# Two graph layers over a 4096 x 4096 adjacency matrix on one core: block (1,2) multiplied inside stage 2, panel 2's row-sum chain one add later, and (5,5)'s low part first in stage 6

## The chip, the core and the metric

The kernel runs on one core of one Trainium2 chip. The metric is device microseconds of that core, the median of three runs; the kernel before takes 476.42 us.

## What is computed

The inputs are x (4096 x 128), a dense array adj (4096 x 4096), two 128 x 128 weight matrices, their biases, and beta (4096). With LN for a layer norm over 128 features without gain, the reference is:

```
A_hat = adj + I
d     = rsqrt(rowsum(A_hat))
x1    = LN(x + (d * A_hat * d) @ x @ W0.T + b0)
s     = 1 / (rowsum(adj) + beta)
out   = LN(x1 + (s * (adj @ x1 + beta * x1)) @ W1 + b1)
```

Everything is float32. The first layer needs the row sums of all of adj before its last terms can be scaled; the second needs all of x1, so adj is read twice but for the blocks that are still on the chip.

## The kernel before

adj is cut into 8 x 8 blocks of 512 x 512 (1 MB each; on the chip 128 partitions x 2048). Block (J, I) holds the columns of panel J for the rows of panel I; `u` followed by J and I in the tables at the file's head is its product in layer 0, `l` the same in layer 1, `s` a sum over a block on TensorE, `r` the row sums of a panel. The program is a list of stages 0 to 7 (stages 0 to 3 from EARLY_ORDER, 4 to 6 by a rule, 7 from STAGE_7) and then the flow (LATE_ORDER and the rest of layer 1). Stage t loads the eight blocks of row panel t and sums them:

- In stages 0 and 1, and for half of stage 2, TensorE sums blocks (sum_block, four matmuls with a column of ones, L892), ScalarE copies the bank (L441) and TensorE makes four row-sum columns (row_sums, L917). `p2` in stage 2 is TensorE's sum over what VectorE has added up in `work` (sum_part).
- In stages 3 to 6 VectorE adds the blocks into `work` (add_block, L584), folds the result (fold, L599 and L602), and TensorE makes the row sums from it (L917).

When row sums of panel t-1 are there, VectorE runs the chain of that panel during stage t: save_rowsum (L609, L617, L618), a power on GpSimd, scale_features (L629 and, from panel 4 on, the split L640 and L641). CHAIN_AT says at which load of stage t the two steps stand in VectorE's program.

A block is multiplied in one of two ways. "Whole" (block_whole, L859): four float32 matmuls of 128 x 512, which the profile shows as eight. "Split" (block_split, L875 to L877): ScalarE rounds each half of the block to hi_a (L431), VectorE subtracts for the low part (lo_use, L591), and TensorE makes twelve faster matmuls. In stage 6 the blocks (5,5), (5,4), (5,2), (5,0), (4,6) and (5,6) are split, and (0,6), (1,6), (5,3), (5,1), (2,6), (3,6) whole. TensorE's order there is u06 u16 u55 u54 u53 u52 u51 u50 u26 u36 u46 r6 u56.

Row panel 7 isn't summed from its blocks: it is loaded once more as eight chunks c0 to c7 of 1 MB, which ScalarE sums (sum_chunk, L436). CHUNKS_IN places their loads, two in stage 4, two in stage 5, four in stage 6. A chunk's sum stands in ScalarE's program ahead of the first block whose position is at least that of the chunk's load plus ROWS_BEHIND.

All loads are issued in order by one queue (SyncE, L360). A load that takes a slot over waits until the slot's block has been used (L353, L355) and added. So an add on VectorE, a product on TensorE or a chunk sum on ScalarE releases the next load. place_blocks works out slots and waits from the orders above. There are 12 slots `blocks`, and early ones (staging, late_y, early) that other tensors take over later. ScalarE's rounding keeps at most six halves ahead of TensorE (NHI).

In VectorE's loop over the loads of a stage, one pending low part (two halves) follows each add, in TensorE's order of use, once its block is there and the chain is through; after the last load comes the fold.

Of the kernel before, what the change touches and what calls it, by code (L numbers as in the profile page):

```python
# [14 lines left out]
FROM_ROWS = 7  # L15
# [7 lines left out]
WHOLE = 4  # L23
# [3 lines left out]
LAST = NP - 1  # L27


CHAIN_AT = {1: (1, 1), 2: (1, 1), 3: (1, 1), 4: (3, 3), 5: (1, 2), 6: (1, 2)}  # L30
ROWS_BEHIND = 5
SPLIT_AHEAD, LATE_Y_AHEAD = 3, 6
DIAGONAL_AHEAD, BETA_AHEAD = 2, 6
COPY_OUT = 2
# [21 lines left out]
EARLY_ORDER = [  # L56
# [4 lines left out]
]  # L61
STAGE_7 = "u07 u17 u66 u65 u27 u64 u63 u37 u62 u60"

# [50 lines left out]
def transfers(stages, flow):  # L114

    use_of = {(u.J, u.I): u for u in [u for st in stages for u in st] + flow if u.layer == 0}
    out = []
    for t in range(FROM_ROWS):
        row = [Load(J, t, J, None if (J, t) in AGAIN else use_of[(J, t)]) for J in range(NP)]
        again = [Load(t - 1, I, None, use_of[(t - 1, I)]) for I in range(t - 1, -1, -1) if (t - 1, I) in AGAIN]  # L120
        out.append(row[:2] + again + row[2:])
    chunks = [Load(None, I, chunk=c) for I in range(FROM_ROWS, NP) for c in range(2 * T)]
    for t, count in CHUNKS_IN.items():
        for n in range(count):
            out[t].insert(len(out[t]) - 2 * n, chunks.pop(0))
    assert not chunks
    here = {(l.J, l.I) for row in out for l in row if l.use}
    late = [u for st in stages[FROM_ROWS:] for u in st] + flow
    out.append([Load(u.J, u.I, None, u) for u in late if u.layer == 1 or (u.J, u.I) not in here])
    return out  # L130
# [11 lines left out]
def read_for_degrees(l):  # L142

    if l.degree_pos < ADDED[l.I]:
        return {"degrees": degree_count(l.I, l.degree_pos)}
    return {"summed": summed_count(l.I, l.degree_pos)}


def place_blocks():

    program, flow = sequence()
    stages = [[u for u in items if isinstance(u, Use)] for items in program]
    load_stages = transfers(stages, flow)
    uses = [u for st in stages for u in st] + flow
    whole = split = 0
# [57 lines left out]
def two_gnn_layers(nc, x, adj, rows, w0t, b0, w1, b1, beta, out):  # L213
# [7 lines left out]
    with ctx:  # L221
# [70 lines left out]
        def slot_of(n):  # L292
            if n < SLOTS:
                return blocks[:, n, :]
            n -= SLOTS
            if n < STAGING_SLOTS:
                return staging_blocks[:, n, :]
            n -= STAGING_SLOTS
            return late_y_blocks[:, n, :] if n < LATE_Y_SLOTS else early_blocks[:, n - LATE_Y_SLOTS, :]

        def low_of(n):
            return low_blocks[:, n, :] if n < SLOTS else low_early[:, n - (SLOTS + STAGING_SLOTS + LATE_Y_SLOTS), :]
# [4 lines left out]
        def diagonal(slot):  # L307

            b = slot_of(slot)
            return bass.AP(b.tensor, b.offset, [b.ap[0], [B + P, T], [1, P]])  # L310
# [106 lines left out]
        def _(act):  # L417
# [15 lines left out]
            def sum_chunk(l):  # L433

                act.wait_ge(block_in[l.slot], l.arrived)
                nc.scalar.activation(slot_of(l.slot), slot_of(l.slot), ACT.Copy,  # L436
                                     accum_out=chunk_sum[:, l.I - FROM_ROWS, l.chunk % 2, l.chunk // 2:l.chunk // 2 + 1]).then_inc(chunks_done, 1)
# [72 lines left out]
            for u in [u for st in stages for u in st]:  # L510
                while chunks and u.position >= chunks[0].position + ROWS_BEHIND:
                    sum_chunk(chunks.pop(0))
# [3 lines left out]
            for n, u in enumerate(flow):  # L516
                while chunks and u.position >= chunks[0].position + ROWS_BEHIND:
                    sum_chunk(chunks.pop(0))
# [31 lines left out]
        def _(vec):  # L550
# [8 lines left out]
            def degree(l):  # L559

                if l.degree_pos < ADDED[l.I]:
                    add_block(l)
                if l.degree_pos == max(l.I, 1):
                    own = load_stages[0][0] if l.I == 0 else l
                    for name, count in read_for_degrees(l).items():
                        vec.wait_ge(degrees if name == "degrees" else summed, count)
                    vec.wait_ge(ident_done, 1)
                    vec.wait_ge(block_in[own.slot], own.arrived)
                    nc.vector.tensor_tensor(diagonal(own.slot), diagonal(own.slot), ident_wide, ALU.add).then_inc(diagonal_ready, 1)

            def add_block(l):
                if l.degree_pos == 0:
                    return
                vec.wait_ge(block_in[l.slot], l.arrived)
                if l.degree_pos == 1:
                    vec.wait_ge(folded, sum(ADDED[r] == NP for r in range(l.I)))
                    vec.wait_ge(part_summed, sum(0 < ADDED[r] < NP for r in range(l.I)))
                    other = load_stages[l.I][0]
                    vec.wait_ge(block_in[other.slot], other.arrived)
                    first = slot_of(other.slot)  # L580
                else:
                    vec.wait_ge(degrees, degree_count(l.I, l.degree_pos) - 1)
                    first = part
                nc.vector.tensor_tensor(part, first, slot_of(l.slot), ALU.add).then_inc(degrees, 1)  # L584

            def lo_use(u, h):

                half = 2 * u.index + h
                vec.wait_ge(hi_ready, half + 1)
                here = slice(h * HALF, (h + 1) * HALF)  # L590
                nc.vector.tensor_tensor(low_of(u.load.slot)[:, here], slot_of(u.load.slot)[:, here],  # L591
                                        hi_a[:, half % NHI, :].bitcast(f32), ALU.subtract).then_inc(lo_ready, 1)

            def fold(t):

                if t in SUMMED:
                    return
                vec.wait_ge(degrees, degree_count(t, NP - 1))
                link(nc.vector.tensor_tensor(part[:, 0:2 * B], part[:, 0:2 * B], part[:, 2 * B:4 * B], ALU.add))  # L599
                if t >= 1:  # L600
                    vec.wait_ge(rowsum_ready, t)
                nc.vector.tensor_tensor(fold_f[:, :], part[:, 0:B], part[:, B:2 * B], ALU.add).then_inc(folded, 1)  # L602
# [146 lines left out]
            for t in range(FROM_ROWS):  # L749
                pending = [u for u in stages[t] if not u.whole]  # L750
                chain = list(zip(CHAIN_AT[t], (save_rowsum, scale_features))) if t >= 1 else []
                needs_y = [u.position for u in stages[t] if u.J == t - 1][:1]
                for n, l in enumerate(load_stages[t]):


                    while chain and (n >= chain[0][0] or l.position > needs_y[0]):
                        chain.pop(0)[1](t - 1)

                    while pending and pending[0].position < l.position:
                        u = pending.pop(0)  # L760
                        lo_use(u, 0)
                        lo_use(u, 1)
                    if l.degree_pos is not None:
                        degree(l)
                        if pending and not chain and pending[0].load.number <= l.number:
                            u = pending.pop(0)
                            lo_use(u, 0)
                            lo_use(u, 1)
                fold(t)
                for u in pending:  # L770
                    lo_use(u, 0)
                    lo_use(u, 1)
# [220 lines left out]
```

## Time and profile before

| | us |
|---|---|
| three runs, median (lowest to highest) | 476.42 (473.76 to 481.33) |
| the profiled execution, its own time | 474.81 |
| its span, first to last instruction | 473.0 |
| TensorE busy | 439.5 (93%) |
| VectorE busy | 357.9 (76%) |
| ScalarE busy | 239.1 (51%) |
| data read and written | 161.43 MB, mean 341 GB/s |

The profiled execution lasts 1.8 us longer than its span. Times in the profile are counted from the span's start. A matmul group "x8" of L859 is one whole block; "x12" of L875 to L877 together is one split block.

### The profile page before, as it was taken

How to read it: one execution, taken by the hardware profiler on the slowest of the kernel's cores; microseconds unless marked ns; L12 is line 12 of the kernel's file. 1: busy time of each engine (PE TensorE's matmuls, PEld its weight loads, DVE VectorE, ACT ScalarE, POOL GpSimd, SP SyncE). 2: the span in 40 equal slices, each digit the busy share in tenths (PEclk: the TensorE clock that was granted, in tenths of full speed). 3: DMA queues.
4: the chain of work that ended last, by engine and by line, in shares of the span. 5: the costliest groups of instructions: out<-in, count | busy, mean ns of one | idle time of the engine just before them, and what ended most of it. 6: DMA issues, size and time to landing. Idle time of an engine off the chain costs nothing.

```text
span 473.0 us, 4941 instructions
## 1 busy us (share of the span) xinstructions
PE 439.5 (93%) x1724; PEld 285.4 (60%) x1724; DVE 357.9 (76%) x546; ACT 239.1 (51%) x314; POOL 39.2 (8%) x46
## 2 busy tenths in 40 slices
PE   4688999999999968999999999899999999999994
PEld 0022434443465544657786677678788888888873
DVE  0020437979699595979667879899999998999793
ACT  1000000003427026735457678868979788888871
POOL 1010101010200200011001110100011010101011
PEclk9559599999999989999999999999999999999999
DMA  8999999899994999999877877899999999997001
GB/s 338 418 417 418 421 420 419 325 427 391 423 411 155 386 422 381 398 422 422 362 256 290 323 283 292 339 335 353 364 379 374 398 362 406 359 412 279 22 1 45
DMA packets 24648, 161.43 MB, mean 341 GB/s; under 512 B 2864, under 2 KB 3376, under 8 KB 5552
## 3 DMA queue, kind: packets, MB, share of 16 engines
q1 hardware_dynamic: 23472, 159.15, 84.5%
q10 hardware_dynamic: 1152, 1.97, 1.1%
q8 instruction: 14, 0.23, 0.2%
q14 instruction: 10, 0.08, 0.0%
HBM read 159.01 MB, written 2.10 MB: 341 GB/s over the span
## 4 chain that ended last, share of the span: by engine, by line
PE 65%; DMA 13%; DVE 11%; SPq 5%; issue 3%; ACT 2%; POOL 0%; DVEq 0%; ACTq 0%; POOLq 0%
PE bank L859 21%; PE bank L875 13%; PE bank L877 13%; PE bank L876 13%; DMA blocks<-adj_in 7%; DVE low_blocks L591 5%; DMA blocks<-rows_in 5%; SPq L360 3%; DVE work L584 3%; PE bank L929 2%; PE bank L892 1%; PE bank L917 1%; ACT hi_a L431 1%; DVE low_early L591 1%; SPq L375 0%
## 5 line engine op out<-in xcount | busy, mean ns | idle before, releaser
L591 DVE TENSOR_TENSOR low_blocks<-blocks,hi_a 128x1024 fp32r<-128x1024 f32 x164 | 194.9, 1216 | 21.3 <-ACT hi_a L431 21.0
L431 ACT ACTIVATE hi_a<-blocks 128x1024 fp32r<-128x1024 f32 x164 | 164.5, 1051 | 37.9 <-PE bank L877 32.3
L875 PE MATMUL bank<-hi_a,hi_x 128*128 128x512 f32 x256 | 103.1, 403 | 2.3 <-DVE low_blocks L591 2.3
L876 PE MATMUL bank<-low_blocks,hi_x 128*128 128x512 f32 x256 | 99.7, 390 | 0.0
L877 PE MATMUL bank<-hi_a,lo_x 128*128 128x512 f32 x256 | 99.7, 390 | 0.0
L859 PE MATMUL bank<-blocks,scaled 128*128 128x512 f32 x200 | 91.1, 610 | 0.0
L859 PEld LDWEIGHTS bank<-blocks,scaled 128*128 128x128 f32 x200 | 38.8, 196 | 45.9 <-issue 45.2
L584 DVE TENSOR_TENSOR work<-work,blocks 128x2048 f32<-128x2048 f32 x23 | 52.6, 2288 | 7.2 <-DMA blocks<-adj_in 6.5
L875 PEld LDWEIGHTS bank<-hi_a,hi_x 128*128 128x128 f32 x256 | 48.1, 188 | 16.4 <-DVE low_blocks L591 5.9
L876 PEld LDWEIGHTS bank<-low_blocks,hi_x 128*128 128x128 f32 x256 | 48.1, 188 | 10.1 <-issue 1.0
L877 PEld LDWEIGHTS bank<-hi_a,lo_x 128*128 128x128 f32 x256 | 48.1, 188 | 10.1
L875 PE MATMUL bank<-hi_a,hi_y 128*128 128x512 f32 x92 | 40.7, 443 | 6.5 <-DVE low_blocks L591 4.7
L408 POOL TENSOR_TENSOR rstd<-vareps,neg_half 128x4 f32<-128x4 f32 x15 | 21.8, 1456 | 222.6 <-DVE vareps L689 222.6
L609 DVE COPY rowsum<-bank 128x4 f32<-128x4 f32 x7 | 1.1, 161 | 47.9 <-PE bank L917 47.9
L877 PE MATMUL bank<-hi_a,lo_y 128*128 128x512 f32 x92 | 36.5, 397 | 0.0
L441 ACT ACTIVATE fold_f<-bank 128x512 f32<-128x512 f32 x3 | 1.8, 597 | 66.6 <-PE bank L892 66.6
L876 PE MATMUL bank<-low_blocks,hi_y 128*128 128x512 f32 x72 | 28.8, 400 | 0.0
L875 PEld LDWEIGHTS bank<-hi_a,hi_y 128*128 128x128 f32 x92 | 17.7, 193 | 14.2 <-issue 10.9
L401 POOL TENSOR_TENSOR power<-clamped,neg_half 128x4 f32<-128x4 f32 x8 | 9.0, 1123 | 196.7 <-DVE clamped L618 196.7
L859 PE MATMUL bank<-blocks,kept_y 128*128 128x512 f32 x56 | 25.2, 592 | 0.0
L436 ACT ACTIVATE blocks<-blocks 128x2048 f32<-128x2048 f32 x5 | 9.6, 1917 | 30.1 <-DMA blocks<-rows_in 30.1
L452 ACT ACTIVATE work<-bank 128x512 f32<-128x512 f32 x15 | 9.0, 599 | 29.7 <-PE bank L877 21.8
(101 smaller groups left out, 381.5 us busy)
## 6 DMA issues: line engine op xcount, KB each, us to landing
blocks<-adj_in SPq DMA_DIRECT2D x120, 1024.0 KB, 5.7
early_blocks<-adj_in SPq DMA_DIRECT2D x12, 1024.0 KB, 16.3
staging_blocks<-adj_in SPq DMA_DIRECT2D x5, 1024.0 KB, 10.9
blocks<-rows_in SPq DMA_DIRECT2D x5, 1024.0 KB, 7.4
late_y_blocks<-adj_in SPq DMA_DIRECT2D x4, 1024.0 KB, 6.2
feat<-x_in SPq DMA_DIRECT2D x8, 256.0 KB, 13.1
out<-work ACTq DMA_DIRECT2D x7, 256.0 KB, 3.4
late_y_blocks<-rows_in SPq DMA_DIRECT2D x1, 1024.0 KB, 15.7
```

Of the source, the lines that this page charges most:

```text
L360: sync.dma_start(slot_of(l.slot), source).then_inc(block_in[l.slot], 16)
L401: nc.gpsimd.tensor_tensor(power[:, :], clamped[:, :], neg_half[:, :], ALU.pow).then_inc(pool_step, 1)
L408: nc.gpsimd.tensor_tensor(rstd[:, :], vareps[:, :], neg_half[:, :], ALU.pow).then_inc(rstd_ready, 1)
L431: nc.scalar.activation(hi_a[:, half % NHI, :], slot_of(u.load.slot)[:, h * HALF:(h + 1) * HALF], ACT.Copy).then_inc(hi_ready, 1)
L436: nc.scalar.activation(slot_of(l.slot), slot_of(l.slot), ACT.Copy, accum_out=chunk_sum[:, l.I - FROM_ROWS, l.chunk % 2, l.chunk // 2:l.chu ...
L584: nc.vector.tensor_tensor(part, first, slot_of(l.slot), ALU.add).then_inc(degrees, 1)
L591: nc.vector.tensor_tensor(low_of(u.load.slot)[:, here], slot_of(u.load.slot)[:, here], hi_a[:, half % NHI, :].bitcast(f32), ALU.subtract). ...
L859: last = nc.tensor.matmul(bank[u.I][:, :], y[:, k * F:(k + 1) * F], slot_of(u.load.slot)[:, k * B:(k + 1) * B], start=opens(u.I), stop=u.c ...
L875: nc.tensor.matmul(dst[:, :], hf, ha, start=start and kk == 0, stop=False)
L876: nc.tensor.matmul(dst[:, :], hf, la, start=False, stop=False)
L877: last = nc.tensor.matmul(dst[:, :], lf, ha, start=False, stop=done)
L929: last = nc.tensor.matmul(dst[:, k * F:(k + 1) * F], agg[:, e % 2, k * P:(k + 1) * P], weights[:, :], start=True, stop=True)
```

## The change

```diff
-CHAIN_AT = {1: (1, 1), 2: (1, 1), 3: (1, 1), 4: (3, 3), 5: (1, 2), 6: (1, 2)}
-ROWS_BEHIND = 5
+CHAIN_AT = {1: (1, 1), 2: (1, 1), 3: (2, 2), 4: (3, 3), 5: (1, 2), 6: (1, 2)}
+ROWS_BEHIND = 6
...
-    "u02 u11 u10 s42 s52 s62 p2 s72 r2",
-    "u12 u03 u13 u22 u21 u20 u23 r3",
+    "u02 u11 u10 s42 s52 u12 s62 p2 s72 r2",
+    "u03 u13 u22 u21 u20 u23 r3",
...
-        out.append(row[:2] + again + row[2:])
+        first = 2 if t <= WHOLE + 1 else 4
+        out.append(row[:first] + again + row[first:])
...
                     if l.degree_pos is not None:
+                        if t == FROM_ROWS - 1 and n == 2:
+                            for u in pending[:1]:
+                                lo_use(u, 0)
+                                lo_use(u, 1)
+                            pending = pending[1:]
                         degree(l)
```

Five edits: u12 moves from the head of stage 3 into stage 2, between the sums of (5,2) and (6,2). The chain of panel 2 stands at the third load of stage 3, not the second. In stage 6 (t = 6 alone) the loads of (2,6) and (3,6) go ahead of the second loads of (5,1) and (5,0). There (5,5)'s low part is made ahead of the add of (2,6), so that each later low part moves up by one add. Chunk sums stand one block later in ScalarE's program.

TensorE at the end of stage 2 (u02, u11, u10, then the sums; L917 is r2; the last row begins stage 3), before:

```order
L859 MATMUL bank<-blocks,scaled 128x512 x8
L859 MATMUL bank<-late_y_blocks,scaled 128x512 x4
L892 MATMUL bank<-early_blocks,ones 32x512 x8
L892 MATMUL bank<-staging_blocks,ones 32x512 x4
L892 MATMUL bank<-work,ones 32x512 x4
L892 MATMUL bank<-early_blocks,ones 32x512 x4
L917 MATMUL bank<-picks,fold_f 128x1 x4
L859 MATMUL bank<-blocks,scaled 128x512 x20
```

and in the changed kernel (its line numbers are one to six higher):

```order
L865 MATMUL bank<-blocks,scaled 128x512 x8
L865 MATMUL bank<-late_y_blocks,scaled 128x512 x4
L898 MATMUL bank<-early_blocks,ones 32x512 x8
L865 MATMUL bank<-blocks,scaled 128x512 x4
L898 MATMUL bank<-staging_blocks,ones 32x512 x4
L898 MATMUL bank<-work,ones 32x512 x4
L898 MATMUL bank<-early_blocks,ones 32x512 x4
L923 MATMUL bank<-picks,fold_f 128x1 x4
L865 MATMUL bank<-blocks,scaled 128x512 x16
```

The four matmuls of u12 now stand ahead of the sum of (6,2), of p2 (the sum over `work`) and of r2.

VectorE between stages 2 and 3 (the last add of stage 2, the chain of panel 2, the first add of stage 3), before:

```order
L584 TENSOR_TENSOR work<-work,blocks 128x2048
L609 COPY rowsum<-bank 128x4
L617 TENSOR_SCALAR positive<-rowsum 128x4
L618 TENSOR_SCALAR clamped<-rowsum 128x4
L629 TENSOR_SCALAR scaled<-feat,dinv 128x128 x4
L650 TENSOR_TENSOR feat<-feat,b_sb 128x512
L584 TENSOR_TENSOR work<-blocks 128x2048
```

and in the changed kernel:

```order
L585 TENSOR_TENSOR work<-work,blocks 128x2048
L585 TENSOR_TENSOR work<-blocks 128x2048
L610 COPY rowsum<-bank 128x4
L618 TENSOR_SCALAR positive<-rowsum 128x4
L619 TENSOR_SCALAR clamped<-rowsum 128x4
L630 TENSOR_SCALAR scaled<-feat,dinv 128x128 x4
L651 TENSOR_TENSOR feat<-feat,b_sb 128x512
```

One add of stage 3, that of (0,3) and (1,3), moved ahead of the chain; the next add still follows it.

VectorE in stage 6, from the low part of (5,2) to the fold (the pairs of low parts are those of (5,2), (5,0), (4,6), (5,6); the adds those of (5,6), (6,6), (7,6)), before:

```order
L591 TENSOR_TENSOR low_early<-early_blocks,hi_a 128x1024 x2
L584 TENSOR_TENSOR work<-work,blocks 128x2048
L591 TENSOR_TENSOR low_early<-early_blocks,hi_a 128x1024 x2
L584 TENSOR_TENSOR work<-work,blocks 128x2048
L569 TENSOR_TENSOR blocks<-blocks,ident 128x4x128
L591 TENSOR_TENSOR low_blocks<-blocks,hi_a 128x1024 x2
L584 TENSOR_TENSOR work<-work,blocks 128x2048
L591 TENSOR_TENSOR low_blocks<-blocks,hi_a 128x1024 x2
L599 TENSOR_TENSOR work<-work 128x1024
L602 TENSOR_TENSOR fold_f<-work 128x512
```

and in the changed kernel (the adds are those of (4,6), (5,6), (6,6), (7,6)):

```order
L592 TENSOR_TENSOR low_early<-early_blocks,hi_a 128x1024 x2
L585 TENSOR_TENSOR work<-work,blocks 128x2048
L592 TENSOR_TENSOR low_blocks<-blocks,hi_a 128x1024 x2
L585 TENSOR_TENSOR work<-work,blocks 128x2048
L592 TENSOR_TENSOR low_blocks<-blocks,hi_a 128x1024 x2
L585 TENSOR_TENSOR work<-work,blocks 128x2048
L570 TENSOR_TENSOR blocks<-blocks,ident 128x4x128
L592 TENSOR_TENSOR low_blocks<-blocks,hi_a 128x1024 x2
L585 TENSOR_TENSOR work<-work,blocks 128x2048
L600 TENSOR_TENSOR work<-work 128x1024
L603 TENSOR_TENSOR fold_f<-work 128x512
```

Behind the low part of (4,6) (third pair from the top) there now stand the add of (6,6), its diagonal (L570), the last pair and the add of (7,6), where before there were the add of (7,6) and the last pair.

## Rows read from the trace of the kernel before

**Rows 1.** The longest waits of TensorE from 51 to 200 us: total, times, longest

```profile
PE bank L875 <- DVE low_blocks L591: 4.7, 2, 4.3
PE bank L875 <- DVE low_early L591: 1.8, 1, 1.8
```

**Rows 2.** Waits of TensorE from 200 us to the end

```profile
PE bank L875 <- DVE low_blocks L591: 2.3, 3, 1.6
```

**Rows 3.** Windows: busy (x) of PE, PEld, DVE, ACT, POOL, clock, DMA share, GB/s

```profile
50.00:58.00 8.00, 8.00 (x16) 4.39 (x17) 4.38 (x10) 0.00 (x0) 1.21 (x2) 0.51 1.01 420
...
170.00:174.00 4.00, 3.75 (x10) 2.99 (x11) 4.00 (x4) 0.00 (x0) 0.00 (x0) 0.57 1.01 422
...
189.00:191.00 2.00, 1.93 (x9) 1.62 (x10) 2.00 (x2) 1.31 (x1) 0.00 (x0) 1.00 0.92 336
...
155.00:180.00 25.00, 20.72 (x67) 12.94 (x67) 18.22 (x20) 4.13 (x5) 3.28 (x2) 0.93 0.99 410
```

**Rows 4.** The chain that ended last, 71 to 154 us: start, us, what

```profile
71.55 24.14 PE bank L859 x56
...
117.27 10.38 DMA blocks<-adj_in
...
153.15 0.33 SPq L360
```

**Rows 5.** TensorE's timeline around r2: start, us, what, and the idle before it

```profile
68.68 1.04 PE L892 MATMUL bank<-early_blocks,ones 128*32 128x512 f32 x8
70.50 1.05 PE L917 MATMUL bank<-picks,fold_f 128*128 128x1 f32 x8 [0.78 <-ACT fold_f L441]
```

**Rows 6.** VectorE's timeline, stages 3 to 5

```profile
71.59 0.16 DVE L609 COPY rowsum<-bank 128x4 f32<-128x4 f32 x1 [8.39 <-PE bank L917]
...
75.26 2.29 DVE L584 TENSOR_TENSOR work<-blocks 128x2048 f32<-128x2048 f32 x1
77.66 2.29 DVE L584 TENSOR_TENSOR work<-work,blocks 128x2048 f32<-128x2048 f32 x1
...
95.58 2.29 DVE L584 TENSOR_TENSOR work<-blocks,late_y_blocks 128x2048 f32<-128x2048 f32 x1 [1.14 <-DMA late_y_blocks<-adj_in]
```

**Rows 7.** The load queue's timeline

```profile
90.09 0.33 SPq L360 DMA_DIRECT2D late_y_blocks<-adj_in  x1
```

**Rows 8.** VectorE's timeline, stage 6

```profile
166.68 2.29 DVE L584 TENSOR_TENSOR work<-work,blocks 128x2048 f32<-128x2048 f32 x1 [4.26 <-DMA blocks<-adj_in]
...
187.69 2.36 DVE L591 TENSOR_TENSOR low_early<-early_blocks,hi_a 128x1024 fp32r<-128x1024 f32 x2 [5.31 <-ACT hi_a L431]
189.97 2.28 DVE L584 TENSOR_TENSOR work<-work,blocks 128x2048 f32<-128x2048 f32 x1
...
192.90 2.35 DVE L591 TENSOR_TENSOR low_blocks<-blocks,hi_a 128x1024 fp32r<-128x1024 f32 x2
195.17 2.29 DVE L584 TENSOR_TENSOR work<-work,blocks 128x2048 f32<-128x2048 f32 x1
...
199.64 1.22 DVE L599 TENSOR_TENSOR work<-work 128x1024 f32<-128x1024 f32 x1
```

**Rows 9.** ScalarE's timeline, stage 6 (L436 sums c7, then c4; L431 rounds)

```profile
174.81 1.92 ACT L436 ACTIVATE blocks<-blocks 128x2048 f32<-128x2048 f32 x1 [21.55 <-DMA blocks<-rows_in]
...
189.69 1.93 ACT L436 ACTIVATE blocks<-blocks 128x2048 f32<-128x2048 f32 x1 [1.08 <-DMA blocks<-rows_in]
...
191.60 5.78 ACT L431 ACTIVATE hi_a<-blocks 128x1024 fp32r<-128x1024 f32 x6
```

**Rows 10.** TensorE's timeline, stage 6: u06 and u16; u52's first matmul; u51; r6

```profile
158.94 7.03 PE L859 MATMUL bank<-blocks,scaled 128*128 128x512 f32 x16
...
180.56 0.79 PE L875 MATMUL bank<-hi_a,hi_y 128*128 128x512 f32 x1
...
183.70 3.59 PE L859 MATMUL bank<-early_blocks,kept_y 128*128 128x512 f32 x8
...
201.64 1.05 PE L917 MATMUL bank<-ones,fold_f 128*128 128x1 f32 x8
```

## The prediction

> **What bounds the kernel now.** I read the page's busy shares first: TensorE is busy for 439.5 of 473.0 us, so a time can change only by what TensorE waits for, and by the clock it has. Then its waits in two stretches. From 200 us to the end it waits 2.3 us in all [rows 2]; from 51 to 200 us the two largest kinds make 6.5 us [rows 1], nearly all of it in stage 6: 4.3 us for a low part, ahead of u55, and 1.8 us for the low part of (5,0). Since TensorE hardly waits behind 200 us, the program's end moves with the moment at which TensorE gets past the last gate of stage 6, which is r6, at 201.64 [rows 10].
>
> Then the windows. In the 4 us behind the 4.3 us wait the granted clock is 0.57, so some 3.4 us are at 1.2 GHz and not at 2.4; behind the 1.8 us wait it is 1.00 [rows 3]. A long wait costs about 1.7 us more than itself, a short one nothing.
>
> Last I read VectorE, ScalarE and the loads. In stage 6 VectorE waits twice: 4.26 us for a block's arrival (the load of (2,6)), then 5.31 us for ScalarE's rounding of (5,0) [rows 8]. ScalarE sat idle 21.55 us for chunk c7 and then rounded (5,2) right behind it; it takes c4 in at 189.69 and only then rounds (4,6), from 191.60 on [rows 9]. The DMA engines are 0.99 busy from 155 to 180 us [rows 3]: everything in stage 6 from the load of (1,6) on arrives as fast as it can. What set that train off is an add of stage 5: it ends at 153.13, and the load queue, which had stood, goes on at 153.15 [rows 4].
>
> **Stages 2 and 3: u12 and the chain.** TensorE has no wait between s52 and s72 that u12 could fill; it is busy up to the 0.78 us ahead of r2 [rows 5]. So u12 lengthens nothing and shortens nothing on TensorE, but what stands behind it comes later by one whole block: 24.14 us for seven blocks [rows 4], 3.44 us each. r2 goes from 70.50 to 73.94, and VectorE's copy of the row sums from 71.59 to 75.03.
>
> VectorE had waited 8.39 us for it [rows 6], and now makes one add meanwhile. That add writes `work`, so it must wait for p2's read of it: s72, right behind p2, begins at 68.68 [rows 5], now at 72.1; the add (2.29) is through at 74.4, before 75.03. It costs nothing, and spares what stood behind the chain. Chain and first step took 75.26 - 71.59 = 3.67 us [rows 6], so the second add begins at 75.03 + 3.67 = 78.70, where it was 77.66. Result: VectorE is 1.04 us later. The title's "two adds" are one here, since the second load of the stage makes the first add.
>
> Does this reach the end? The add of stage 3 that ends at 90.06 releases the load at 90.09 [rows 7], and the first add of stage 4 waits for just that load, at 95.58, idle 1.14 [rows 6]. Stage 4's adds run back to back, and the last one releases the loads of stage 5, of which the one at 117.27 ends a wait of VectorE 10.38 us later [rows 4]. From there VectorE alternates adds and low parts without a wait up to 153.13. Each link is a wait for the link before it, so I pass the whole 1.04 us on. Bounds: 0, if some link has slack that I don't see, and 3.44, if the chunk of time by which r2 is late went through undiminished (the loads that s62 and s72 release are 3.44 us late too; by their bytes the transfers in flight last until about 73.3, just long enough).
>
> The other edits in stages 4 and 5 come to nothing: with ROWS_BEHIND at 6 the sum of c2 goes behind the rounding of (4,5), and both lie in ScalarE's idle time.
>
> **Stage 6: what is won.** In the times of before, without the 1.04. The load of (2,6) goes out two loads earlier. A block of 1.05 MB takes 2.56 us at 410 GB/s [rows 3], so it lands about 5 us earlier than at 166.68, near 161.5. VectorE is through with what precedes it at 166.68 - 4.26 = 162.42 [rows 8] and isn't held. It makes (5,5)'s low part up to 164.7. TensorE ends u06 and u16 at 158.94 + 7.03 = 165.97 [rows 10] and goes straight on: the 4.3 us and the slow clock behind them are gone. An add (2.2), a low part (2.27) and an add follow, to 171.4, the end of the add of (3,6). The two durations are the steps of [rows 8]: 195.17 - 192.90, and 199.64 - 195.17 less one low part.
>
> **Stage 6: what takes it back.** Next is the low part of (5,2). ScalarE rounds that block behind c7's sum, as before, and c7's load is still the seventh of the train, so it lands at 174.8, its sum ends and the rounding begins at 174.81 + 1.92 = 176.73 [rows 9]. The first half takes 0.96 (5.78 for six [rows 9]), until 177.7, and the first half of the low part 1.2 (2.36 for two [rows 8]), until 178.9. VectorE idles from 171.4 to 177.7. A whole block is 3.44 us and a split one 183.70 - 180.56 = 3.1 less the 0.4 by which it overlaps the whole one ahead of it, 2.77 [rows 10]; TensorE is through with u55, u54 and u53 at 174.9 and idles 4 us to 178.95. So the first wait has moved by three blocks, and u52 starts 1.6 us ahead of its old 180.56 [rows 10]. The low part of (5,0) is then better off: ROWS_BEHIND lets ScalarE round it ahead of c5 instead of behind it, about one chunk sooner, and TensorE no longer waits the 1.8 us.
>
> The gate at the end is r6, which needs the fold of all adds. Every low part stands one add earlier now, so that of (4,6) stands ahead of the add of (6,6), not behind it, and it waits for the rounding behind c4. c4 is the last of the train's chunks and arrives no earlier: 189.69, rounding from 191.60, first half ready at 192.55 [rows 9]. Before, the wait for c5 (5.31 us) was followed by that low part, then an add and the diagonal, 2.93 together, done while c4 came and was summed [rows 8]. Now nothing is left to do in that time. From there:
>
> - low part of (4,6) 2.27, add of (6,6) and diagonal 2.93, low part of (5,6) 2.27, add of (7,6) 2.3, fold 1.26 and 0.69: 11.7 us, to 204.3;
> - before: from 192.90, low part 2.27, add 2.2, low part 2.27, fold 1.95 (r6 begins at 201.64, the fold at 199.64): 8.69, to 201.59 [rows 8].
>
> So r6 is 2.70 us later, whatever TensorE won before. TensorE finishes u46 at 197.6 or, with slow matmuls behind its 4.1 us wait, 199.2, and idles 5 to 6.7 us to 204.34. Bounds: 0, if ScalarE gets at the rounding 2.7 us sooner, and 5.3, the whole wait of [rows 8] once more.
>
> That idle stretch is longer than the one which brought the clock to half. I price the restart at 1.7 us, the row of the nearest stretch (0.57 over 4 us) [rows 3]. Bounds: 0, as behind the 1.8 us wait, and 3.9, as from 50 to 58 us, where the clock stood at 0.51 with TensorE fully busy.
>
> The Trainium skill ("TensorE: Matmul & The Clock Gate", Part 1) says that the number of slow matmuls at such a ramp varies from run to run and gives 6, 11 and 14 for one kernel; by the 0.2 us that one costs more here that would be 1.2 to 2.8 us. The row has about eight, inside that; by the page the sum could be 0.5 lower or 1.1 higher.
>
> **Behind stage 6.** Layer 0's last loads take `blocks` slots in place of two early ones, so eleven loads wait for a block two positions later; they are still about twelve products ahead of their use, over 30 us at 2.77 and more each, and even the load of [rows 4] that waits its turn in a full train takes 10.38. Nothing.
>
> **Sum.** 1.04 + 2.70 + 1.7 = 5.4 us on the profiled execution's 474.81: 480.2. That execution is 1.6 us under the median of the three runs, so I set 481.0, half way.
>
> **The rivals.**
>
> - Both waits simply go, and r6 isn't late. Then TensorE gains 4.3 + 1.7 + 1.8 and loses 1.04: 474.81 - 6.8 = 468.0. For it: no wait for the fold stands ahead of r6 today. It decides when VectorE's fold ends before TensorE is through u46, at about 195; for that c4 would have to come some 9 us sooner, through engines that are 0.99 busy. 9%.
> - r6 is late, but the clock isn't at half behind it: 3.7 us, 478.5. For it: the 1.8 us wait had no fall behind it. Against: the wait is 5 us or more. 22%.
> - The delay of r2 starves the loads: the ones behind s62 and s72 leave 3.44 us late, and all of that passes. 2.4 us more: 482.6. Against: the bytes in flight. 10%.
> - The 1.04 is absorbed by a slack, and the lateness of r6 mostly by the waits behind 200 us [rows 2]: about 475.5 to 477. Against: those waits begin after 287 us on VectorE, which follows TensorE there, so they move along. 12%.
>
> **Numbers.** The forecast has 47%. The range runs from 474.5, under the absorbed case, to 485.5, where r2's delay and a long slow ramp come together; it leaves out the gain (9%) and the far end of the slow side. A change of 2% is 9.5 us, which is about what this kernel's measurement tells from none (its three runs lie 7.6 us apart). Only an even larger gain than the first rival's would be faster by that; slower by it needs the upper bounds of two terms. 3% faster, 90% within, 7% slower.
>
> **What would show it.** r2's first matmul near 73.9 and the second add of stage 3 near 78.7. The load queue going on at 154.2 in place of 153.15. No wait ahead of u55; one of about 4 us ahead of u52, and none ahead of u50. VectorE idle about 5 us ahead of (4,6)'s low part, the fold ending near 205.3, r6 near 205.4, with a TensorE wait for fold_f of 5 us or more and a clock near 0.57 in the 4 us behind it. The forecast is wrong if r6 comes at 201.6 or sooner, and its second term if TensorE's wait there is for anything but the fold.

## The result, and the profile after

| | before | after |
|---|---|---|
| median of the runs | 476.68 us | 481.42 us (480.3 to 484.3) |
| ratio of after to before | | 1.0121, 95% interval 1.0085 to 1.0157 |
| the profiled execution | 474.81 us, span 473.0 | 484.3 us, span 482.4 |

The 476.68 us of before is the median of six runs; the three behind the 476.42 us given above are among them. The change makes the kernel 1.2% slower by the ratio, 1.0% by the medians alone, which is within 2%. The forecast was 481.0. The profiled execution of after happens to be the longest of its six runs, so its span shows 9.4 us more than before's, where the medians show 4.7. A second trace of the same kernel has a span of 479.9 us. I read both.

TensorE's waits in the first trace of after, from 51 to 200 us and then from 200 us on (total, times, longest):

```profile
PE bank L881 <- DVE low_early L592: 4.4, 1, 4.4
PE bank L923 <- DVE fold_f L603: 3.1, 2, 2.5
...
PE bank L881 <- DVE low_blocks L592: 0.4, 1, 0.4
```

```profile
PE bank L923 <- DVE fold_f L603: 5.9, 1, 5.9
PE bank L881 <- DVE low_blocks L592: 2.3, 3, 1.6
```

L881 is the L875 of before. The wait of 4.3 us for a low part in `low_blocks` is gone (0.4 is left), one of 4.4 us stands at `low_early`, which is (5,2)'s, and there is a new one of 5.9 us for the fold, at r6 [rows 1, 2]. TensorE's timeline of stage 6 has them in place (start, us, what, idle before):

```profile
160.24 7.03 PE L865 MATMUL bank<-blocks,scaled 128*128 128x512 f32 x16
166.71 0.79 PE L881 MATMUL bank<-hi_a,hi_y 128*128 128x512 f32 x1
...
180.59 0.77 PE L881 MATMUL bank<-hi_a,hi_y 128*128 128x512 f32 x1 [4.44 <-DVE low_early L592]
...
185.85 4.06 PE L865 MATMUL bank<-blocks,kept_y 128*128 128x512 f32 x8
...
208.21 1.86 PE L923 MATMUL bank<-ones,fold_f 128*128 128x1 f32 x8 [5.94 <-DVE fold_f L603]
```

u55 follows u06 and u16 at once (166.71), u52 waits, r6 waits; against [rows 10] r6 is 6.57 us later. The four small matmul pairs of r6 take 1.86 us where they took 1.05. VectorE and ScalarE say why:

```profile
179.22 2.36 DVE L592 TENSOR_TENSOR low_early<-early_blocks,hi_a 128x1024 fp32r<-128x1024 f32 x2 [6.50 <-ACT hi_a L432]
...
196.41 2.36 DVE L592 TENSOR_TENSOR low_blocks<-blocks,hi_a 128x1024 fp32r<-128x1024 f32 x2 [7.68 <-ACT hi_a L432]
198.69 2.28 DVE L585 TENSOR_TENSOR work<-work,blocks 128x2048 f32<-128x2048 f32 x1
201.01 0.69 DVE L570 TENSOR_TENSOR blocks<-blocks,ident 128x512 f32<-128x512 f32 x1
201.62 2.35 DVE L592 TENSOR_TENSOR low_blocks<-blocks,hi_a 128x1024 fp32r<-128x1024 f32 x2
203.89 2.29 DVE L585 TENSOR_TENSOR work<-work,blocks 128x2048 f32<-128x2048 f32 x1
206.21 1.23 DVE L600 TENSOR_TENSOR work<-work 128x1024 f32<-128x1024 f32 x1
```

```profile
176.24 1.91 ACT L437 ACTIVATE blocks<-blocks 128x2048 f32<-128x2048 f32 x1 [23.35 <-DMA blocks<-rows_in]
...
193.43 1.91 ACT L437 ACTIVATE blocks<-blocks 128x2048 f32<-128x2048 f32 x1 [3.48 <-DMA blocks<-rows_in]
...
195.34 3.88 ACT L432 ACTIVATE hi_a<-blocks 128x1024 fp32r<-128x1024 f32 x4
```

The first wait of VectorE is for (5,2), rounded behind c7; the second for (4,6), rounded behind c4. Behind the latter the add of (6,6), its diagonal, the last low part and the add of (7,6) are still to do, where before a part of them lay ahead of it [rows 8, 9]. A window shows TensorE's granted clock behind r6 (after the busy times: clock, DMA share, GB/s):

```profile
208.00:214.00 6.00, 5.79 (x18) 4.92 (x19) 2.43 (x10) 1.06 (x1) 1.21 (x2) 0.50 0.73 306
```

Six microseconds at 0.50, that is at 1.2 GHz, where [rows 3] has 0.57 over four.

In stages 2 and 3, TensorE around r2 and r3, VectorE, and the load queue:

```profile
69.71 1.04 PE L898 MATMUL bank<-early_blocks,ones 128*32 128x512 f32 x8
71.53 1.05 PE L923 MATMUL bank<-picks,fold_f 128*128 128x1 f32 x8 [0.78 <-ACT fold_f L442]
...
95.77 1.05 PE L923 MATMUL bank<-ones,fold_f 128*128 128x1 f32 x8 [2.48 <-DVE fold_f L603]
```

```profile
73.04 2.29 DVE L585 TENSOR_TENSOR work<-blocks 128x2048 f32<-128x2048 f32 x1 [11.18 <-DMA blocks<-adj_in]
75.25 0.15 DVE L610 COPY rowsum<-bank 128x4 f32<-128x4 f32 x1
...
78.92 2.29 DVE L585 TENSOR_TENSOR work<-work,blocks 128x2048 f32<-128x2048 f32 x1
...
97.06 2.29 DVE L585 TENSOR_TENSOR work<-blocks,late_y_blocks 128x2048 f32<-128x2048 f32 x1 [1.35 <-DMA late_y_blocks<-adj_in]
```

```profile
91.36 0.33 SPq L361 DMA_DIRECT2D late_y_blocks<-adj_in  x1
...
154.49 0.33 SPq L361 DMA_DIRECT2D blocks<-adj_in  x1
```

The second add of stage 3 begins at 78.92, 1.26 us later than in [rows 6], the load it leads to leaves 1.27 later [rows 7], and stages 4 and 5 pass it on: the queue goes on at 154.49, 1.34 later than in [rows 4]. But the moved add waited for neither r2 nor p2: it waited until 73.04 for its block to land. The wait of 2.48 us at r3 is new and wasn't forecast. It reached nothing: in the second trace r3 comes at 96.06 without a wait, and the queue goes on at 154.41, as here.

### The profile page after: what moved, and what is told of

It is laid out like the page before. It is cut to its first block, busy times and chain, and to the rows that moved or that the text cites. A ratio compares the mean times of both kernels' runs of the same rounds, so it can differ in the third digit from the quotient of the medians.

```text
span 482.4 us, 4939 instructions
## 1 busy us (share of the span) xinstructions
PE 442.4 (92%) x1724; PEld 288.3 (60%) x1724; DVE 358.0 (74%) x546; ACT 239.0 (50%) x314; POOL 39.2 (8%) x46
## 4 chain that ended last, share of the span: by engine, by line
PE 48%; DMA 19%; DVE 19%; SPq 5%; issue 5%; ACT 3%; POOL 1%; DVEq 0%; ACTq 0%; POOLq 0%
DMA blocks<-adj_in 14%; PE bank L881 13%; PE bank L883 12%; PE bank L882 12%; DVE work L585 9%; PE bank L865 7%; DMA blocks<-rows_in 6%; DVE low_blocks L592 6%; SPq L361 3%; PE bank L935 2%; ACT hi_a L432 1%; DVE low_early L592 1%; SPq L374 0%; SPq L376 0%; SPq L375 0%
## 5 line engine op out<-in xcount | busy, mean ns | idle before, releaser
L592 DVE TENSOR_TENSOR low_blocks<-blocks,hi_a 128x1024 fp32r<-128x1024 f32 x170 | 202.2, 1217 | 31.6 <-ACT hi_a L432 31.2
L432 ACT ACTIVATE hi_a<-blocks 128x1024 fp32r<-128x1024 f32 x170 | 170.7, 1051 | 48.3 <-PE bank L883 40.2
L881 PE MATMUL bank<-hi_a,hi_x 128*128 128x512 f32 x256 | 103.1, 403 | 2.3 <-DVE low_blocks L592 2.3
L865 PE MATMUL bank<-blocks,scaled 128*128 128x512 f32 x184 | 84.7, 614 | 0.0
L865 PEld LDWEIGHTS bank<-blocks,scaled 128*128 128x128 f32 x184 | 35.8, 197 | 42.7 <-issue 42.4
L881 PEld LDWEIGHTS bank<-hi_a,hi_x 128*128 128x128 f32 x256 | 48.1, 188 | 16.4 <-DVE low_blocks L592 5.9
L585 DVE TENSOR_TENSOR work<-work,blocks 128x2048 f32<-128x2048 f32 x21 | 48.0, 2288 | 2.8 <-DMA blocks<-adj_in 2.1
L881 PE MATMUL bank<-hi_a,hi_y 128*128 128x512 f32 x92 | 42.2, 459 | 4.8 <-DVE low_early L592 4.4
L883 PE MATMUL bank<-hi_a,lo_y 128*128 128x512 f32 x92 | 37.6, 408 | 0.0
L882 PE MATMUL bank<-low_blocks,hi_y 128*128 128x512 f32 x84 | 33.5, 398 | 0.0
L865 PE MATMUL bank<-blocks,kept_y 128*128 128x512 f32 x64 | 29.2, 600 | 0.0
L881 PEld LDWEIGHTS bank<-hi_a,hi_y 128*128 128x128 f32 x92 | 18.4, 200 | 11.8 <-issue 8.4
```

The source lines that it names most:

```text
L432: nc.scalar.activation(hi_a[:, half % NHI, :], slot_of(u.load.slot)[:, h * HALF:(h + 1) * HALF], ACT.Copy).then_inc(hi_ready, 1)
L865: last = nc.tensor.matmul(bank[u.I][:, :], y[:, k * F:(k + 1) * F], slot_of(u.load.slot)[:, k * B:(k + 1) * B], start=opens(u.I), stop=u.c ...
L881: nc.tensor.matmul(dst[:, :], hf, ha, start=start and kk == 0, stop=False)
L882: nc.tensor.matmul(dst[:, :], hf, la, start=False, stop=False)
L883: last = nc.tensor.matmul(dst[:, :], lf, ha, start=False, stop=done)
```

## The experiments

Each ratio is against the kernel before on the same chip. Three chips were used: one for the second trace and the first runs on stages 2 and 3, one for stage 6 alone, the low parts put back, the first run of ten blocks behind and the kernel before with only that, and one for the rest.

**The changed kernel again**, for a second trace.

> The changed kernel once more, for a second trace. If c4's late arrival (193.4 us, 3.7 later than before, where 1.0 was forecast) belongs to the change, it is there again; if it was chance, c4 lands near 191.1, r6 begins near 205.8 and the span is 2 us shorter than 482.4. r6 waits 5 to 6 us for the fold either way. Ratio to before 1.010 to 1.013.

481.64 us, ratio 1.0108 (1.0073 to 1.0143), span 479.9. ScalarE takes c4 in at 191.13, and r6 follows:

```profile
191.13 1.91 ACT L437 ACTIVATE blocks<-blocks 128x2048 f32<-128x2048 f32 x1 [2.95 <-DMA blocks<-rows_in]
```

```profile
184.98 3.59 PE L865 MATMUL bank<-blocks,kept_y 128*128 128x512 f32 x8
...
205.91 1.87 PE L923 MATMUL bank<-ones,fold_f 128*128 128x1 f32 x8 [5.00 <-DVE fold_f L603]
```

So the 2.3 us by which c4 is later in the first trace come and go with one and the same kernel. In stage 3 this trace differs as well. VectorE:

```profile
75.54 0.16 DVE L610 COPY rowsum<-bank 128x4 f32<-128x4 f32 x1 [0.16 <-PE bank L923]
...
79.21 2.29 DVE L585 TENSOR_TENSOR work<-work,blocks 128x2048 f32<-128x2048 f32 x1
```

The moved add's block lands at 73.09, but r2 begins at 74.45, and the chain waits 0.16 us for it. Here r2 is the last gate, as forecast, and not the block.

**Stages 2 and 3 alone, then their two edits apart.**

```diff
-CHAIN_AT = {1: (1, 1), 2: (1, 1), 3: (1, 1), ...
+CHAIN_AT = {1: (1, 1), 2: (1, 1), 3: (2, 2), ...
-    "u02 u11 u10 s42 s52 s62 p2 s72 r2",
-    "u12 u03 u13 u22 u21 u20 u23 r3",
+    "u02 u11 u10 s42 s52 u12 s62 p2 s72 r2",
+    "u03 u13 u22 u21 u20 u23 r3",
```

> The edits of stages 2 and 3 alone (u12 moved, chain one add later). Forecast: the second add of stage 3 begins 1.0 to 1.3 us later than before (near 78.9), everything behind passes it on, the load queue goes on in stage 5 near 154.4, stage 6 is as before; 1.3 us slower, ratio 1.003. Rival 'absorbed': ratio 1.000 with r6 at 201.6. Rival 'starved loads': 3.4 us, ratio 1.007.

477.81 us, ratio 1.0028 (0.9997 to 1.0058): 1.3 us by the ratio, the forecast's size, though the interval just reaches 1. The second add of stage 3 begins at 78.77. Stage 6 isn't "as before" in this trace: the queue goes on only at 156.18, c4's sum starts at 193.47, and r6 is at 206.66, 5.0 us late. It is the longest of the ten runs. In stage 5 VectorE waits 2.11 us for a block where it waits 0.71 with the chain's edit alone; why that block is late isn't shown.

The chain's edit alone:

> The chain of panel 2 one add later, alone. The trace of the changed kernel shows the moved add waiting for its block to land, at 73.0, not for r2. If that is the gate, the add ends at 75.3 and the second one begins near 78.9, 1.3 us later than before, though r2 is at its old time: ratio 1.003. If the gate were p2, as the prediction had it, the add would be over at 71.0 and the second add would begin at 75.3, 2.3 us earlier than before: ratio 0.995.

477.99 us, ratio 1.0027 (0.9997 to 1.0057). VectorE:

```profile
73.04 2.29 DVE L584 TENSOR_TENSOR work<-blocks 128x2048 f32<-128x2048 f32 x1 [9.98 <-DMA blocks<-adj_in]
75.25 0.15 DVE L609 COPY rowsum<-bank 128x4 f32<-128x4 f32 x1
...
78.92 2.29 DVE L584 TENSOR_TENSOR work<-work,blocks 128x2048 f32<-128x2048 f32 x1
```

Here r2 begins at 69.94, with u12 where it was, and still the second add is at 78.92, as with both edits. The chain alone, ready since about 71, stands behind an add whose block lands at 73.04. In the first trace of after that is the whole cost of both edits. This trace also shows the lateness reach the end: the queue goes on at 154.55, c4's sum starts 1.51 us later than in [rows 9], r6 1.50 later than in [rows 10], and the span is 1.6 us longer.

```profile
203.14 1.05 PE L917 MATMUL bank<-ones,fold_f 128*128 128x1 f32 x8
```

u12 alone, twice (the second with five rounds):

> u12 moved alone. r2 and the chain come one block (3.44 us) later and both adds stand behind the chain: if TensorE sets the chain, VectorE is 3.4 us later from stage 3 on and the kernel 3.4 us slower, ratio 1.007. If TensorE has a gap there that u12 fills, or a slack behind takes it, ratio 1.000 to 1.003.

> u12 alone once more. If it gains, ratio 0.997 again with an interval clear of 1; if the first result was scatter, 1.000 to 1.003 as its trace says (r6 0.9 us later than before, the same time behind it).

475.46 us, ratio 0.9967 (0.9941 to 0.9993), then 477.4 us, 1.0005 (0.9973 to 1.0036). The gain of the first didn't come back, and neither trace shows one: r6 is at 202.56 and 201.99. The 3.4 us of loss that I had put on record don't show in the medians either. In the first trace, TensorE around the sums of stage 2:

```profile
62.52 1.06 PE L892 MATMUL bank<-early_blocks,ones 128*32 128x512 f32 x8 [0.64 <-DMA early_blocks<-adj_in]
70.71 1.05 PE L917 MATMUL bank<-picks,fold_f 128*128 128x1 f32 x8 [0.78 <-ACT fold_f L441]
```

r2 is at 70.71, not at 73.94. In these traces TensorE was at 2.4 GHz from 50 us on (1.00 from 50 to 58 us, 0.51 in [rows 3]), so it was early at the sums of stage 2. Kernels with the old order then wait there for blocks to land (1.24 us ahead of s62 in the next kernel's trace), and u12 fills that wait. With the clock late, as in the second trace of the changed kernel, r2 comes at 74.45, the forecast's case. The kernel "with u12 moved as well" further down, its chain in the old place, was traced with the clock late too (0.51 from 50 to 58 us). Its r2 is at 74.40, and the first add of stage 3 is 3.90 us later than in [rows 6]:

```profile
79.16 2.29 DVE L586 TENSOR_TENSOR work<-blocks 128x2048 f32<-128x2048 f32 x1
```

So the delay of a whole block is real in an execution of that kind; how often it comes isn't shown, only that the medians don't have it.

**Stage 6 alone** (order of the loads, (5,5)'s low part, ROWS_BEHIND):

```diff
-ROWS_BEHIND = 5
+ROWS_BEHIND = 6
-        out.append(row[:2] + again + row[2:])
+        first = 2 if t <= WHOLE + 1 else 4
+        out.append(row[:first] + again + row[first:])
+                        if t == FROM_ROWS - 1 and n == 2:
+                            for u in pending[:1]:
+                                lo_use(u, 0)
+                                lo_use(u, 1)
+                            pending = pending[1:]
```

> The edits of stage 6 and ROWS_BEHIND alone; stages 2 and 3 as before. Forecast: no wait ahead of u55, one of 4 us ahead of u52, VectorE idle 5 us or more ahead of the low part of (4,6), r6 2.7 us later than before (near 204.4) and slow matmuls behind it (1.7 to 2.8 us): 4.4 to 5.5 us slower, ratio 1.009 to 1.012. Rival 'both waits go': ratio 0.984. Rival 'no slow clock': 2.7 us, ratio 1.006.

480.15 us, ratio 1.0084 (1.0052 to 1.0115): 4.0 us, against 4.4 in the forecast. TensorE, at s62 with the wait ahead of it, and at r6:

```profile
65.79 1.07 PE L898 MATMUL bank<-staging_blocks,ones 128*32 128x512 f32 x8 [1.24 <-DMA staging_blocks<-adj_in]
...
203.37 1.36 PE L923 MATMUL bank<-ones,fold_f 128*128 128x1 f32 x8 [4.04 <-DVE fold_f L603]
```

**The last two low parts back behind their old adds.** On top of the stage 6 kernel:

```diff
-                        if pending and not chain and pending[0].load.number <= l.number:
+                        if pending and not chain and pending[0].load.number <= l.number and not (t == FROM_ROWS - 1 and l.J == t - 1):
```

> As the stage 6 kernel, but the low parts of (4,6) and (5,6) stand behind the adds of (6,6) and (7,6) again, as before the change. If the fold behind the add of (6,6) is what makes r6 late, r6 is back at 201.7, while the first block of stage 6 starts at once and the wait is at u52 instead; TensorE waits 2 to 4 us for the fold and may restart slow: ratio 1.000 to 1.004. If r6 is late for another reason, 1.009 as in the stage 6 kernel.

475.06 us, ratio 0.9985 (0.9945 to 1.0024). VectorE's wait for (4,6), and TensorE at u52 and r6:

```profile
192.97 2.36 DVE L592 TENSOR_TENSOR low_blocks<-blocks,hi_a 128x1024 fp32r<-128x1024 f32 x2 [2.58 <-ACT hi_a L432]
```

```profile
179.14 0.77 PE L881 MATMUL bank<-hi_a,hi_y 128*128 128x512 f32 x1 [4.36 <-DVE low_early L592]
...
201.72 1.05 PE L923 MATMUL bank<-ones,fold_f 128*128 128x1 f32 x8 [1.48 <-DVE fold_f L603]
```

With each of the last two low parts one add later again, the add of (6,6) and its diagonal are done ahead of (4,6)'s, and all that stage 6 had lost is back. There is no gain, though the wait ahead of u55 is gone: it stands at u52 now, and r6 is at its old time.

**Chunk sums seven blocks behind in stage 6**, again on the stage 6 kernel. LATE_BEHIND holds for the chunks loaded in stage 6:

```diff
+LATE_BEHIND = 7
-                while chunks and u.position >= chunks[0].position + ROWS_BEHIND:
+                while chunks and u.position >= chunks[0].position + (LATE_BEHIND if chunks[0].number > 52 else ROWS_BEHIND):
```

> As the stage 6 kernel, with the stage 6 chunk sums seven blocks behind: ScalarE rounds (5,2) ahead of c7, but (4,6) still behind c4. If c4's place alone sets r6, the 4 us wait ahead of u52 goes and r6 stays at 203.4 with a longer wait for the fold: as slow as the stage 6 kernel, ratio 1.007 to 1.010. If c7's place counted too, r6 comes 2 us or more sooner.

480.26 us, ratio 1.0073 (1.0046 to 1.0100). ScalarE rounds (5,2) long before c7 lands and TensorE doesn't wait ahead of u52. What it waits for:

```profile
192.39 0.47 PE L882 MATMUL bank<-hi_a,hi_y 128*128 128x512 f32 x1 [1.18 <-DVE low_blocks L593]
...
202.82 1.86 PE L924 MATMUL bank<-ones,fold_f 128*128 128x1 f32 x8 [7.46 <-DVE fold_f L604]
```

A wait of 4 us taken out, nothing gained: TensorE only arrives at r6 earlier and waits there longer. r6 is still 14.78 us behind c4's sum: c4's place sets it and c7's doesn't.

**Ten blocks behind**, which puts all four roundings of stage 6 ahead of the chunks that they stood behind:

```diff
-LATE_BEHIND = 7
+LATE_BEHIND = 10
```

> As the stage 6 kernel, but the sums of the four chunks of stage 6 stand ten blocks behind their loads on ScalarE (the other four stay at six), so that the roundings of (5,2), (5,0), (4,6) and (5,6) no longer stand behind a chunk that has yet to land. If my reading is right that ScalarE's order, by c7 and c4, makes both waits, then neither u52 nor the low part of (4,6) waits, the fold ends near 192 and r6 is at 193 to 196: 7 us faster than before, ratio 0.985. If the chunks' arrival is not the gate, r6 stays at 204 and the ratio at 1.009.

> The fastest kernel once more, for a narrower interval: ratio 0.978 to 0.981, r6 near 193.6, and 271.5 us from r6 to the end as in the kernel before.

466.13 us, ratio 0.9781 (0.9702 to 0.9861), and in five rounds 467.19 us, 0.9789 (0.9746 to 0.9831). ScalarE rounds (5,2) and (4,6) first, and c4 holds up nothing; the fold and r6:

```profile
158.37 1.06 ACT L433 ACTIVATE hi_a<-early_blocks 128x1024 fp32r<-128x1024 f32 x1 [5.18 <-PE bank L884]
...
175.41 2.00 ACT L433 ACTIVATE hi_a<-blocks 128x1024 fp32r<-128x1024 f32 x2
...
190.25 1.92 ACT L438 ACTIVATE blocks<-blocks 128x2048 f32<-128x2048 f32 x1 [4.50 <-DMA blocks<-rows_in]
```

```profile
188.24 2.28 DVE L586 TENSOR_TENSOR work<-work,blocks 128x2048 f32<-128x2048 f32 x1
190.56 1.23 DVE L601 TENSOR_TENSOR work<-work 128x1024 f32<-128x1024 f32 x1
```

```profile
193.74 0.95 PE L924 MATMUL bank<-ones,fold_f 128*128 128x1 f32 x8
```

c4 lands at 190.25, no earlier than the 189.69 of [rows 9], and r6 comes 7.9 us ahead of its time in [rows 10], behind the end of u46 and without a wait for the fold. This version beats both kernels, that of before by about 10 us, more than the 7 expected. The second trace has r6 at 192.47, and 271.3 us behind it. Both intervals lie below 1 and reach across 0.98, so whether the gain is over 2% isn't settled.

With u12 moved as well:

> The fastest kernel with u12 moved. If moving u12 gains 1.6 us as it seemed alone, 0.3% faster than the fastest kernel; if that gain was the scatter of runs, the same to 0.3% slower, since VectorE's chain of panel 2 comes 0.6 us (TensorE at full clock early) to 3.9 us later.

466.49 us, ratio 0.9789 (0.9742 to 0.9837): the same. The traced execution, the one with the late clock, took 470.38 us and is the longest of its six; its r6 is at 197.12.

**The kernel before with only that** (ten blocks behind, the rest untouched):

> The kernel before with only that: chunk sums of stage 6 ten blocks behind. The wait for the load of (2,6) ahead of u55 stays (4.3 us and slow matmuls), the one ahead of (5,0)'s low part goes; adds no longer wait for roundings, so the fold ends where the adds' blocks allow, near 196: 3 to 5 us faster, ratio 0.990 to 0.994. If the two loads moved ahead matter nothing, as fast as the kernel with all edits of stage 6 and ten blocks.

472.9 us, ratio 0.9933 (0.9896 to 0.9970). TensorE at u55 and r6:

```profile
169.37 0.77 PE L876 MATMUL bank<-hi_a,hi_y 128*128 128x512 f32 x1 [4.54 <-DVE low_blocks L592]
```

```profile
198.62 0.95 PE L918 MATMUL bank<-ones,fold_f 128*128 128x1 f32 x8
```

The wait for (2,6)'s load stays. ScalarE's order alone gives 0.7%, and 2.2% together with the edits of stage 6, on the same chip. So those edits are worth something after all, but only once ScalarE's order lets them through. Which of them it is, the loads' order or the low parts made one add earlier, isn't shown: no run has one without the other under this order of ScalarE.

## Why the prediction was right, and where it was off

Two differences, taken from the traces, carry the argument. "Behind c4" is r6's start less the start of c4's sum; "behind r6" is the span less r6's start. The last column is TensorE's granted clock over the 8 us from r6's start.

| trace | r6 | behind c4 | behind r6 | clock |
|---|---|---|---|---|
| before | 201.64 | 11.95 | 271.4 | 1.00 |
| stages 2 and 3 alone | 206.66 | 13.19 | 271.3 | 1.00 |
| low parts back | 201.72 | 11.73 | 271.4 | 1.00 |
| after, first trace | 208.21 | 14.78 | 274.2 | 0.63 |
| after, second trace | 205.91 | 14.78 | 274.0 | 0.65 |
| stage 6 alone | 203.37 | 14.78 | 274.6 | 0.57 |
| seven behind | 202.82 | 14.78 | 274.1 | 0.64 |
| ten behind | 193.74 | 3.49 | 271.4 | 1.00 |

Where r6 is 14.78 behind c4 it waits for the fold. In the row of stages 2 and 3 alone it waits for nothing: TensorE comes to it straight from its own products, late by a wait of 3.49 us at u50 and slow matmuls behind it.

**r6 is the gate, and it is late by the order of low parts and adds.** Right. In all four traces (three kernels) with that order, and with c4's sum ahead of (4,6)'s rounding, r6 stands 14.78 us behind c4; the forecast had 204.34 - 189.69 = 14.65. Undoing that one order alone takes it back. That c4's place on ScalarE is the cause, and not its arrival, is shown by the kernel with ten blocks.

**The wait moves from u55 to u52 and gains nothing.** Right: 4.44 us at 180.59, forecast 4 us at 178.95 + 1.04. The wait ahead of (5,0)'s low part is gone, as forecast.

**1.04 us from stages 2 and 3.** The size was about right (1.26 and 1.55 at the second add in the two traces, 0.28% in the runs), but a step was wrong. The forecast let the moved add run from 72.1, behind p2, and made r2, late by u12, the only gate of the chain. Measured, the add waits to 73.04 for its block, and its end at 75.3 is a second gate, 1.3 us of cost that is there whether u12 is moved or not. Which of the two is last depends on the clock: in the first trace the add's end, in the second r2, by 0.16 us. That they lie so near each other made the number come out, and that is luck. The rows of before have the add at 75.26, behind the chain, and don't say when its block had landed; I took it as landed. And "TensorE has no wait that u12 could fill" held for that one execution and not for those in which the clock was up sooner.

**It is passed on undiminished to the end.** Right in the traces: 1.26 us at the second add, 1.27 and 1.34 at the queue in the first trace of after, and with the chain's edit alone 1.50 at r6 and 1.6 in the span. In the runs 1.0028 is not clear of 1.

**The restart at half clock, 1.7 us.** Too low: behind r6 the four traces with a wait of 4 us and more for the fold take 2.6 to 3.3 us longer than the others, and theirs is the clock that is low there. A wait of 1.48 us (low parts back) has no fall behind it. The term lay within the bounds of 0 and 3.9.

By the traces the terms are 1.3 + 2.8 + 2.6 to 3.3, so 6.7 to 7.4 us; by the ratios the change is 1.1 to 1.2%, 5.1 to 5.8 us, and stage 6 alone 4.0 where its trace has 2.8 + 3.3. The difference is not explained by a row: the kernel before has runs up to 481.3 us of which I have no trace, and medians of 475.5 to 476.9, so its one profiled execution, at 474.81, is likely a short one. I had put half of that distance into the 481.0. That the total came within half a microsecond is partly luck too: the restart was 0.9 to 1.6 us short, and the 0.8 us of that half way, added for another reason, made up for most of it.

## What to carry to other kernels

An instruction that waits for a transfer holds back everything behind it on its in-order engine. Put the work whose input is there ahead of it: here that gave 0.7% alone and 2.2% with the edits of stage 6, while those edits without it cost 0.8%, and nothing once the last two low parts were back behind their adds. Ahead of a reordering, find the gate that all paths meet (r6) and work out when its last input is done in the new order; a wait removed upstream of it only makes the engine arrive earlier. And before an add is moved up into a wait, ask when its data lands, not only when its engine is free.

## What the runs showed of the hardware

The same wait of TensorE doesn't cost the same twice. Behind u52's wait, 4.44 us in one trace and 4.48 in the other, the twelve matmuls of u52 take 185.85 - 180.59 = 5.26 us and 184.98 - 180.58 = 4.40 us, and 2.77 at full clock. The Trainium skill ("TensorE: Matmul & The Clock Gate", Part 1) says that the number of slow matmuls varies between runs of one kernel; these traces agree. So does the stretch from 50 to 58 us, whose clock was 0.51 in before and in the second trace of after, 0.79 in the first, and 1.00 with u12 alone.

A transfer can land late though its queue isn't full. In the two traces of after, from 189 to 193 us, while c4 was under way:

```profile
189.00:193.00 4.00, 4.00 (x17) 2.77 (x16) 0.00 (x0) 0.95 (x2) 0.00 (x0) 1.00 0.73 254
```

```profile
189.00:193.00 4.00, 4.00 (x16) 2.65 (x15) 0.00 (x0) 1.87 (x2) 0.00 (x0) 1.00 1.01 402
```

In the first the DMA engines are 0.73 busy at 254 GB/s and c4 lands at 193.4, in the second 1.01 at 402 GB/s and it lands by 191.1. The next load waits for c5's sum, which in the first ended at 189.9, so the queue held nothing behind c4 up to then. Some DMA engines had run dry while others still moved parts of c4: that is my reading; no view here shows the engines one by one, and what delays c5 and c4 in some executions stays open.
